# Attention block kernel: the projection's last pair finished inside attention, and twelve row-maximum blocks moved beside the projection's last five pairs

## The edit

The last pair (k = 19) is only multiplied in the projection's phase. Its two PSUM banks are attention's two accumulation banks AV. Its rotation runs in attention's batch 0 on VectorE, its sums in batch 0 and its low half in batch 1 on GpSimd, its high half in batch 1 on ScalarE; its store comes behind the load of unit 2 on the DMA queue, and the load of Wo behind that. All 48 early blocks run beside the last five pairs (10, 10, 10, 10 and 8 of them), at new places between the matmuls. Unit 0's maxima are reduced inside pair 18, transposed before the last 12 matmuls of pair 19, and stored after pair 18. The constants of attention (ones, and two rows of the third key buffer) are set in the projection's phase, and ScalarE executes one exponential there.

```diff
-EARLY_BLOCKS, BESIDE_BLOCKS = MAX_LEAD * QB, BB
+EARLY_BLOCKS = MAX_LEAD * QB
+LAST_PAIR = NTB * NPAIR - 1
...
-        PR = [[ps(f"pr{i}{h}", [P, TB], F32) for h in range(2)] for i in range(2)]
+        PR = [[ps(f"pr{h}", [P, TB], F32) for h in range(2)], K.last_pair]
...
         def beside(k):
-            n = BESIDE_BLOCKS // NPAIR + 1
+            n = EARLY_BLOCKS // NPAIR + 1
             first = (k - (LAST_PAIR + 1 - NPAIR)) * n
-            return range(first, min(first + n, BESIDE_BLOCKS)) if first >= 0 else range(0)
+            return range(first, min(first + n, EARLY_BLOCKS)) if first >= 0 else range(0)
...
# projection, SyncE
-                if k == LAST_PAIR:
-                    sp.wait_ge(K.rows_out, 1)
-                    store_rows(sp, K, 0)
-                store(k, t, j)
+                if k < LAST_PAIR:
+                    store_pair(sp, K, k)
...
+            sp.wait_ge(K.rows_out, 1)
+            store_rows(sp, K, 0)
...
# projection, GpSimd
+                if k < LAST_PAIR:
+                    rotated_low(nc, pool, K, k)
+                if k == LAST_PAIR:
+                    pool.wait_ge(tr_ok, NT - 1)
+                    pool.wait_ge(K.r_lo, LAST_PAIR)
+                    nc.gpsimd.memset(K.kst[2][96:98, :], MS).then_inc(const_ok, 1)
...
# projection, VectorE
                 for G in beside(k):
                     greatest_of_block(nc, dve, K, MB[G % M_RING], G)
-                if k == LAST_PAIR:
-                    greatest_of_unit(nc, dve, K, 0)
-                rotate(k, t)
+                    if G == BB - 1:
+                        greatest_of_unit(nc, dve, K, 0)
...
+                if k < LAST_PAIR:
+                    rotate(nc, dve, K, PR[k % 2], k)
...
-            for G in range(BESIDE_BLOCKS, EARLY_BLOCKS):
-                greatest_of_block(nc, dve, K, MB[G % M_RING], G)
...
# projection, ScalarE
-                rotated_high(k)
+                if k < LAST_PAIR:
+                    rotated_high(nc, act, K, k)
...
+            act.wait_ge(K.rows_t, 1)
+            copy_rows(nc, K, VP[0][:])
+            act.wait_ge(rstd_ok, NT)
+            nc.scalar.activation(sd[:, 0:1], sd[:, 0:1], ACT.Exp).then_inc(std_ok, 1)
...
# projection, TensorE
+                places = [16 * i // len(blocks) for i in range(1, len(blocks))] + [15] if blocks else []
...
-                        if (half * NC + c) % 2 == 1 and blocks:
+                        if half * NC + c in places:
                             multiply_for_max(nc, pe, K, MB[blocks[0] % M_RING], blocks.pop(0))
+                        if k == LAST_PAIR and (half, c) == (1, 4):
+                            pe.wait_ge(K.maug_ok, 1)
+                            pe.wait_ge(sc_ok, N_GROUPS + 1)
+                            turn_rows(nc, K, VP[0][:])
...
-            pe.wait_ge(K.maug_ok, 1)
-            pe.wait_ge(sc_ok, N_GROUPS + 1)
-            turn_rows(nc, K, VP[0][:])
-            for G in range(BESIDE_BLOCKS, EARLY_BLOCKS):
-                multiply_for_max(nc, pe, K, MB[G % M_RING], G)
...
# attention, SyncE
+            load(2)
+            store_pair(sp, K, LAST_PAIR)
             for i in range(2):
                 sp.wait_ge(K.r_out[i], 64 * NTB * NPAIR // 2)
-            load(2)
             sp.dma_start(K.wo_raw, wo.rearrange("p (c n) -> p c n", c=NC)).then_inc(wo_in, 16)
...
# attention, TensorE, before the first product with V into AV
+                if first and bank < 2:
+                    pe.wait_ge(K.r_mul, 2 * LAST_PAIR + 2)
...
# attention, ScalarE, after batch 1's exponentials
+                if g == 1:
+                    rotated_high(nc, act, K, LAST_PAIR)
...
# attention, VectorE, between the two halves of batch 0
+                if g == 0:
+                    rotate(nc, dve, K, K.last_pair, LAST_PAIR)
...
# attention, GpSimd
-            nc.gpsimd.memset(ones[:], 1.0).then_inc(const_ok, 1)
-            pool.wait_ge(const_ok, 1)
-            nc.gpsimd.memset(K.kst[2][96:98, :], MS).then_inc(const_ok, 1)
...
+                if g == 0:
+                    rotated_sums(nc, pool, K, LAST_PAIR)
+                elif g == 1:
+                    rotated_low(nc, pool, K, LAST_PAIR)
```

More of the change, by code:

```diff
@@ L193, in copy_rows, with rotate, rotated_sums, rotated_high @@
     nc.scalar.activation(K.mrow[:], bank.bitcast(F16)[0:2 * GQ * UT, 0:P], ACT.Copy).then_inc(K.rows_out, 1)
+def rotate(nc, dve, K, banks, k):
+    t0 = k // NPAIR % 2 * TB
+    dve.wait_ge(K.p_mm, k + 1)
+    wait(dve, K.r_lo, k - 1)
+    for out, half in ((K.ra, 0), (K.rb, 1)):
+        src = banks[half][:, None, :].broadcast_to([P, 2, TB])
+        nc.vector.tensor_tensor(out[:, k % 2, :, :], src, K.tab[:, :, t0:t0 + TB], ALU.mult).then_inc(K.r_mul, 1)
+def rotated_sums(nc, pool, K, k):
+    pool.wait_ge(K.r_mul, 2 * k + 2)
+    for half, op in ((0, ALU.subtract), (1, ALU.add)):
+        nc.gpsimd.tensor_tensor(K.ra[:, k % 2, half, :], K.ra[:, k % 2, half, :], K.rb[:, k % 2, 1 - half, :], op)\
+            .then_inc(K.r_add, 1)
+def rotated_high(nc, act, K, k):
+    act.wait_ge(K.r_add, 2 * k + 2)
+    wait(act, K.r_out[k % 2], 64 * (k // 2))
+    nc.scalar.activation(K.rhl[:, k % 2, :, 0, :], K.ra[:, k % 2, :, :], ACT.Copy).then_inc(K.r_hi, 1)
+def rotated_low(nc, pool, K, k):
+    pool.wait_ge(K.r_hi, k + 1)
+    nc.gpsimd.tensor_tensor(K.rhl[:, k % 2, :, 1, :], K.ra[:, k % 2, :, :], K.rhl[:, k % 2, :, 0, :], ALU.subtract)\
+        .then_inc(K.r_lo, 1)
+def store_pair(sp, K, k):
+    t, j = divmod(k, NPAIR)
+    sp.wait_ge(K.r_lo, k + 1)
+    dram = K.k_dram if j == 0 else K.q_dram
+    row = 0 if j == 0 else (j - 1) * GW
+    for half in range(2):
+        for hl in range(2):
+            dst = dram[hl, row:row + GW, t * TB:(t + 1) * TB]
+            dst = dst.rearrange("(h x d) n -> h x d n", x=2, d=HALF)[:, half, :, :]
+            sp.dma_start(dst, K.rhl[:, k % 2, half, hl, :]).then_inc(K.r_out[k % 2], 16)
 def phase_project(nc, K, x, wqkv, wo, szs, tables):
@@ L204, in phase_project @@
         spare = K.wos[:].rearrange("p c n -> p (c n)").bitcast(F32)
-        tab = spare[:, 0:2 * T].rearrange("p (x n) -> p x n", x=2)
-        ra, rb = (spare[:, 2 * T + i * 4 * TB:2 * T + (i + 1) * 4 * TB].rearrange("p (k x n) -> p k x n", k=2, x=2)
+        tab = K.tab = spare[:, 0:2 * T].rearrange("p (x n) -> p x n", x=2)
+        K.ra, K.rb = (spare[:, 2 * T + i * 4 * TB:2 * T + (i + 1) * 4 * TB].rearrange("p (k x n) -> p k x n", k=2, x=2)
                   for i in range(2))
-        rhl = spare[:, 2 * T + 8 * TB:2 * T + 12 * TB].bitcast(F16).rearrange("p (k h x n) -> p k h x n", k=2, h=2, x=2)
+        K.rhl = spare[:, 2 * T + 8 * TB:2 * T + 12 * TB].bitcast(F16).rearrange("p (k h x n) -> p k h x n", k=2, h=2, x=2)
         ident32 = sb("ident32", [P, P], F32)
@@ L213, in phase_project @@
         own = sb("own", [P, 16], F32)
-        ones = sb("ones", [P, P], F32)
+        ones = K.ones
         top = sb("top", [P, 16], F32)
@@ L238, in phase_project @@
         v_mm, v_out = sem("v_mm"), sem("v_out")
-        p_mm, r_mul, r_add, r_hi, r_lo = (sem(n) for n in ("p_mm", "r_mul", "r_add", "r_hi", "r_lo"))
-        r_out = K.r_out
+        p_mm, r_mul, r_out = K.p_mm, K.r_mul, K.r_out
         MB = [XP[:, 4 * i:4 * i + 4, :].rearrange("p c q -> p (c q)") for i in range(2)] + [VP[1][:]]
@@ L247, in pairs @@
             return [(k, k // NPAIR, k % NPAIR) for k in range(NTB * NPAIR)]
-        LAST_PAIR = NTB * NPAIR - 1
         def beside(k):
-            n = BESIDE_BLOCKS // NPAIR + 1
+            n = EARLY_BLOCKS // NPAIR + 1
             first = (k - (LAST_PAIR + 1 - NPAIR)) * n
-            return range(first, min(first + n, BESIDE_BLOCKS)) if first >= 0 else range(0)
+            return range(first, min(first + n, EARLY_BLOCKS)) if first >= 0 else range(0)
         def next_tile(k):
@@ L292, in load_z @@
                 sp.dma_start(zs[:, i % 2, :], szs[i]).then_inc(z_in, 16)
[L294 to L303, removed]
             load_x(0)
@@ L367, in _ @@
             for k, t, j in pairs():
[L368 to L371, removed]
+                if k < LAST_PAIR:
+                    rotated_sums(nc, pool, K, k)
                 if k + 3 < N_GROUPS:
                     low(k + 3)
-                pool.wait_ge(r_hi, k + 1)
-                nc.gpsimd.tensor_tensor(rhl[:, k % 2, :, 1, :], ra[:, k % 2, :, :], rhl[:, k % 2, :, 0, :],
-                                        ALU.subtract).then_inc(r_lo, 1)
+                if k < LAST_PAIR:
[4 more added lines that the diff above has]
+                    nc.gpsimd.memset(K.kst[2][96:98, :], MS).then_inc(const_ok, 1)
         @block.vector
@@ L442, in weight_low @@
                     .then_inc(lo_dve, 1)
[L444 to L454, removed]
             def ffn_bound(m):
@@ L524, in _ @@
                     greatest_of_block(nc, dve, K, MB[G % M_RING], G)
-                if k == LAST_PAIR:
-                    greatest_of_unit(nc, dve, K, 0)
-                rotate(k, t)
```

(25 more changed lines are left out.)

## What the kernel has to compute

```python
x = x + layernorm(attention(layernorm(x), Wq, Wk, Wv, Wo))      # x: 2 x 1024 x 1024, float32
x = x + layernorm(ffn(layernorm(x), int4 gate, up, down))       # 1024 -> 2752 -> 1024, SiLU gate

def attention(x, Wq, Wk, Wv, Wo):                               # 32 query heads, 8 key heads, 32 wide
    q, k, v = heads(x @ Wq.T), heads(x @ Wk.T), heads(x @ Wv.T)
    q, k = q * cos + rotate_half(q) * sin, k * cos + rotate_half(k) * sin
    scores = where(causal, (q @ k.T) / sqrt(32), lowest)
    return (softmax(scores) @ v) @ Wo.T
```

## The kernel as it stood

| what | value |
| --- | --- |
| median of 3 runs | 2387.53 us (2386.7 to 2391.1) |
| the profiled execution's own time, its span | 2386.41 us, 2384.7 us |
| TensorE busy over the span | 2291.1 us (96%) |
| VectorE, ScalarE, GpSimd busy | 1359.2, 854.6, 641.0 us |
| L168, VectorE, reduce of one row-maximum block | x528, mean 684 ns |
| L857, ScalarE, exponential of one block of scores | x576, mean 696 ns |
| L661, TensorE, the projection's matmuls | x960, busy 217.8 us |
| L155, TensorE, row-maximum matmuls in attention | x1392, busy 136.9 us |
| TensorE's wait at 317.55 us for VectorE (L168), in the last pair | 1.43 us |
| attention, 350 to 360 us: TensorE busy, granted clock | 9.94 of 10 us, 1.00 |

### Its profile

One profiled execution on the slowest core, in us unless ns is written; L12 is line 12 of the kernel. 1 busy time (PEld: TensorE's weight loads), 2 busy tenths in 40 slices (PEclk: granted clock), 3 DMA queues, 4 the chain that ended last, 5 costly groups with the idle time before them and its releaser, 6 DMA issues.

```text
span 2384.7 us, 48136 instructions
## 1 busy us (share of the span) xinstructions
PE 2291.1 (96%) x20344; PEld 1268.2 (53%) x20437; DVE 1359.2 (57%) x2080; ACT 854.6 (36%) x1375; POOL 641.0 (27%) x491
## 2 busy tenths in 40 slices
PE   6899989999999999999999999999999999999998
PEld 4445557777777764444444444444444544444443
DVE  6644466667677643878766666666666678100100
ACT  3311136777777673334333333323333222000000
POOL 2533332223223221342433333323323200100010
PEclk9999989999999999999999999999999999999999
DMA  4323131221221202222333232232321486614110
GB/s 168 138 92 98 42 115 31 54 52 33 55 48 37 55 22 89 80 88 82 78 89 75 59 80 75 67 80 64 78 73 48 121 213 163 214 36 131 36 36 36
DMA packets 117863, 192.51 MB, mean 81 GB/s; under 512 B 15952, under 2 KB 83280, under 8 KB 114736
## 3 DMA queue, kind: packets, MB, share of 16 engines
q1 hardware_dynamic: 117648, 189.42, 28.2%
HBM read 138.81 MB, written 50.05 MB: 79 GB/s over the span
## 4 chain that ended last, share of the span: by engine, by line
PE 47%; DVE 2%; SPq 2%; DMA 1%; issue 1%; ACT 0%; DVEq 0%; ACTq 0%
PE d_ps L1281 32%; PE d_ps L1307 14%; SPq L1175 1%; DVE wos L1631 1%; DVE region L1642 1%; DMA d_zn<-in_down_sz 1%; DMA held<-h_rows 0%; SPq L1159 0%; DVE wos L1621 0%; DVE wos L1619 0%; DVE wos L1636 0%; SPq L1152 0%; DVE d_o_st L1649 0%; DVE region L1813 0%; ACT region L1457 0%
## 5 line engine op out<-in xcount | busy, mean ns | idle before, releaser
L168 DVE TENSOR_REDUCE mpart<-b_m 128x4 f32<-128x512 f32 x528 | 328.2, 684 | 166.1 <-PE b_m L155 166.0
L1281 PE MATMUL d_ps<-region,d_wc 128*128 128x512 f16 (+1 forms) x1848 | 403.0, 381 | 8.2 <-ACT wos L1408 6.5
L1281 PE MATMUL d_ps<-region,held 128*128 128x512 f16 (+1 forms) x1848 | 400.7, 379 | 0.0
L857 ACT ACTIVATE region<-b_st,k_score 128x512 f32<-128x512 f32 x576 | 349.6, 696 | 87.9 <-PE b_st L801 87.1
L1281 PEld LDWEIGHTS d_ps<-region,d_wc 128*128 128x128 f16 (+1 forms) x1848 | 185.1, 100 | 223.8 <-issue 12.2
L1281 PEld LDWEIGHTS d_ps<-region,held 128*128 128x128 f16 (+1 forms) x1848 | 184.9, 100 | 213.9
L820 PE MATMUL b_av<-region,held 128*32 128x128 f32 x4608 | 233.8, 275 | 0.0
L820 PE MATMUL b_av<-region,b_ones 128*32 128x128 f32 x4608 | 231.3, 273 | 0.0
L661 PE MATMUL a_pr<-region 128*128 128x512 f16 x960 | 217.8, 382 | 0.6 <-ACT held L563 0.6
L1649 DVE BATCH_NORM_STATS2 d_o_st<-d_ps 128x6 f32<-128x512 f32 x32 | 20.7, 689 | 318.7 <-PE d_ps L1307 318.7
L1307 PE MATMUL d_ps<-region,wos 128*128 128x512 f16 (+1 forms) x864 | 188.5, 379 | 1.9 <-DMA held<-h_rows 1.9
(11 more groups left out here) (214 smaller groups left out, 2966.3 us busy)
## 6 DMA issues: line engine op xcount, KB each, us to landing
early<-q_rows SPq DMA_DIRECT2D x48, 256.0 KB, 4.5
wos<-in_gu_sz SPq DMA_DIRECT2D x40, 256.0 KB, 6.6
h_rows<-d_xin SPq DMA_DIRECT2D x40, 256.0 KB, 2.6
h_rows<-d_x SPq DMA_DIRECT2D x40, 256.0 KB, 3.0
d_zn<-in_gu_sz SPq DMA_DIRECT2D x36, 256.0 KB, 6.8
early<-in_x SPq DMA_DIRECT2D x16, 512.0 KB, 6.1
q_rows<-wos SPq DMA_DIRECT2D x64, 128.0 KB
d_xin<-in_x SPq DMA_DIRECT2D x16, 512.0 KB, 4.2
```

Of the source, the lines that this page charges most:

```text
L168: nc.vector.tensor_reduce(K.mpart[:, :, l, s - base(l)], bank.rearrange("p (h c) -> p h c", h=GQ), AX.X, ALU.max)\
L857: nc.scalar.activation(p32[:, G % RING, :], ST[G % ST_RING][:], ACT.Exp, scale=K.k_score[:, place_of(u)[1] // 2:place_of(u)[1] // 2 + 1]). ...
L1281: last = nc.tensor.matmul(bank(e, j)[0:w, :], wc[c % 2][:, j, a, k, 0:w], K.X[:, 4 * b:4 * b + 4, FACTOR[j], x, k, :], start=(j in OPENS a ...
```

## Timing with the edit

New time over old: 0.9975, so close to no change.

The changed kernel takes 2381.77 us (median of 11 runs, 2379.75 to 2384.91) against 2387.53 us before (11 runs, 2385.31 to 2392.53): 5.8 us less, ratio 0.9975, 95% interval 0.9966 to 0.9984. Timed once more on another chip it was 2381.5 us against 2388.48 us, ratio 0.9970 (0.9959 to 0.9981). The forecast was 2378.1 us.

What follows compares the result with a forecast made beforehand. TensorE was taken to bound the kernel before and after the change, at 96% of the span. The terms -11.7 + 3.9 - 0.8 - 2.0 + 1.2 = -9.4 us gave 2378.1 us, from 2374 to 2383 in 8 cases of 10.

Steps and rivals of the forecast that it cites:

- The border: Between the last pair and the first scores: about 1.1 us left of 12.8, removing 11.7 us.
- The price of the blocks in the pairs: In the last pairs: twelve moved blocks and five mask matmuls add 3.9 us; the last pair's shorter wait gives minus 0.8.
- The start of attention: Batch 0 at full clock: minus 2.0 us; VectorE's rotation there holds TensorE early in batch 1: plus 1.2 us.
- What follows the stretch: After the start of attention: what is saved passes to the end, as TensorE bounds all that follows.
- The sum: Whole kernel: all terms together give -9.4 us, for a time of 2378.1 us.
- The strongest rival: Rotation starves banks, thin work in batches 0 to 3 prolongs half clock 25 us, reduces stall pairs: 2393 us; slower 0.03.

## Review

### Why the prediction was right in direction and too large

**Main cause of the gain: the last pair's chain and the twelve blocks had hidden behind each other at the phases' border, and both left it.** The time from the last pair's end to the first scores fell from 12.8 to 0.4 us. With the blocks moved and the chain (rotation, sums, halves, store) left it stayed at 11.7 us and the kernel was slower (ratio to the kernel before 1.0015, 1.0005 to 1.0025); with the chain moved and the blocks left it was 8.4 us (ratio 0.9985). Only both together gave 5.8 us, 2387.53 to 2381.77. Of the 12.3 us, 1.1 belong to a third part, the constants that GpSimd had set after the phase change and now sets before it: with the chain left in place the time from the end of the store's issue to the first scores fell from 1.9 to 0.8 us.

**The border: right, slightly too small.** The forecast left 1.1 us there and so removed 11.7; 0.4 us is left and 12.3 went, because VectorE's last reduce ends just as the last matmul does (328.12 and 328.04 us).

**The price of the blocks in the pairs: right.** Forecast 3.9 us less 0.8 of a shorter wait, 3.1 in all. The stage from the first pair to the last became 3.2 us longer (280.8 to 284.0), and the wait in the last pair fell from 1.43 to 0.56 us. From pair 13's rotation to the last pair's end six traces with all 48 blocks beside the pairs have 79.9 us, and two with 36 have 76.65.

**The start of attention: the step that failed.** The forecast said that batch 0 would run at full clock (minus 2.0 us) and that the rotation would hold TensorE for 1.2 us, minus 0.8 in all. The stretch from the first scores to ScalarE's copy of unit 1's row maxima, some 30 us behind the border, became 2.4 us longer instead (28.0 to 30.4), a miss of 3.2 us. The full clock in batch 0 was worth what the forecast said or a little more: with the rotation cut to 32 of 512 columns, and so with full clock and almost no wait, the stretch took 25.6 us, 2.4 less than before. Two things came on top.

First, the wait was 2.17 us, not 1.2. The forecast let six exponentials of 0.70 us, 4.2 in all, pace batch 0 in 5.3 us without saying what the rest was. In the changed kernel seven exponentials in a row took 4.15 us, and TensorE was through batch 0's matmuls in 2.9 us. So it came to the ring of three banks, which VectorE's reduces free, while VectorE was still rotating.

Second, and larger, the forecast put the half clock behind this wait at nothing. It counted the wait at its own length and expected the half clock to go with the border. It came back in the wait, for some 7 us at 1.2 GHz, and now lay over the products: six blocks of them took 4.85 us in place of 2.76.

The sizes come from two runs. With the rotation cut to 32 columns the wait was 0.16 us, the clock stayed full and the stretch took 25.6 us. With the rotation kept and nine more matmuls (1.95 us) put into the wait, the clock also stayed full and the stretch took 27.6 us, 2.8 us less than in the changed kernel in spite of the added work. So minus 2.4 for the old half clock, plus 2.0 for the wait and plus 2.8 for the new half clock make the 2.4 us. Both the changed kernel and the one with the filled wait were profiled in two executions, which agree within 0.1 us in this stretch. How much of the 2.8 us the whole kernel would gain isn't settled: the medians on one chip were 2381.5 and 2379.45 us, with overlapping intervals, and the profiled executions lost it again behind attention, between 1.9 and 2.1 ms, where a further spell of half clock came that the two of the changed kernel don't have.

**What follows the stretch: right.** The forecast said that what is saved passes to the end; from the copy of unit 1's maxima to the end the kernels before and after both need 2020.2 us.

**The sum.** Stage by stage -12.3 + 3.2 + 2.4 = -6.7 us; the medians gave -5.8 and, on another chip, -7.0. The forecast was -9.4: the border came out 0.6 better, the pairs 0.1 and the start of attention 3.2 worse. The measured 2381.77 us lies near the upper end of the forecast's 2374 to 2383. The strongest rival (starved banks, 25 us more at half clock, stalls in the pairs, ending at 2393 us) had the starved banks right. It blamed thin work in the first batches for the half clock, which stayed full over the same work once the rotation was short, and it had the size wrong: the half clock lasted some 7 us in all, against 14 before. Its stalls in the pairs did not come.

The Trainium skill, "TensorE: Matmul & The Clock Gate", section "HAM oscillation — how this bites in real kernels", describes that a wait long enough to lower the clock makes the work behind it start at half rate. The traces agree: the granted clock is 1.00 up to the wait of 2.17 us, 0.50 behind it, and 1.00 throughout the stretch where the wait was filled or gone. The same page, section "Back-to-back issue gap", gives the gap of an isolated matmul in ns as its columns over 1.2 at half clock, and over 2.4 plus 2.5 at full; for 512 columns that is an estimate of 427 and 216 ns. The trace of the changed kernel has 0.43 us at half clock (a score matmul of 512 columns and a block of four with 512 together took the 0.86 us from 334.30 to 335.16) and 0.22 us at full (the same two took the 0.45 us from 341.67 to 342.12).

### What to carry to other kernels

When two independent pieces of work sit at one border, moving either alone may win little or lose (8.4 and 11.7 us of 12.8 were left here, 0.4 with both moved); price the border with each of them left there. Work moved off a border onto the engine that frees a ring of banks can hold the engine that fills it for nearly the moved work's whole length (2.17 of 2.35 us here). Price a wait of some 2 us on TensorE by what stands behind it as well: if the clock falls, dense matmuls behind it pay nearly double until it rises (4.85 us against 2.76 here). And where a gain shows in its stage and not in the total, compare the later stages one by one: here the loss lay over 1.5 ms behind the gain.

### What the runs showed of the hardware that was not expected

A wait of 2.17 us brought the half clock, in both executions of the changed kernel, although TensorE had been busy nearly all the time up to it; the waits of 0.56 us in the last pair and 0.41 us at the phase change did not. The length of a wait alone doesn't tell: before the change a wait of 1.43 us in the last pair left the clock at 1.00, and with the chain left at the border TensorE stood idle from 327.27 us and the clock was still 1.00 up to 332.5. Nor does it take one long wait: with only the chain moved, TensorE was held to one block per 0.6 us by VectorE's reduces, no single wait on record was over 0.2 us, and the clock fell at about 329.6 us. Nine matmuls whose result is overwritten, 1.95 us of work, made the stretch 2.8 us shorter: in it, filling a wait was worth more than the work it took. And a phase change where every engine is ready costs TensorE only 0.4 us, where 1.1 us was forecast.
